# Residual additions in eight pieces, output products in two halves, filler matmuls in the preparation, and value products kept together on TensorE

**Trace summary.** How to read it: one execution, slowest core, us unless ns; L and a number is a source line. 1 busy time by engine, 2 the same in 40 slices (tenths; PEclk the granted TensorE clock), 3 DMA queues, 4 the chain that set the end, 5 groups by cost and what they waited for, 6 DMA issues and landing times.

```text
span 2769.0 us, 57252 instructions
## 1 busy us (share of the span) xinstructions
PE 2605.1 (94%) x21508; PEld 1594.4 (58%) x21508; DVE 2341.9 (85%) x4175; ACT 2073.0 (75%) x3887; POOL 1373.4 (50%) x1768
## 2 busy tenths in 40 slices
PE   4559999999997999999999999999999999999998
PEld 3349989999996445545445454554544545455453
DVE  3358888888886999999989899999998999989894
ACT  2248777887785688788877888878887788887786
POOL 2225555655552355454654545545465454554544
PEclk7579999999999899999999999999999999999999
DMA  2005475554556646465464654646546466464640
GB/s 72 1 31 166 162 191 178 182 181 162 177 173 172 115 71 122 65 112 111 67 115 62 117 103 73 122 62 115 106 71 120 65 113 110 68 118 72 103 86 17
DMA packets 315172, 299.58 MB, mean 108 GB/s; under 512 B 97174, under 2 KB 265516, under 8 KB 314668
## 3 DMA queue, kind: packets, MB, share of 16 engines
q1 hardware_dynamic: 313344, 295.55, 50.0%
q10 hardware_dynamic: 1552, 0.36, 0.1%
HBM read 175.27 MB, written 120.06 MB: 107 GB/s over the span
## 4 chain that ended last, share of the span: by engine, by line
PE 53%; ACT 5%; DMA 4%; issue 1%; DVE 0%; POOLq 0%; POOL 0%; ACTq 0%
PE t_y L1554 18%; PE t_r L1540 15%; PE t_a L1490 12%; ACT t_prob L1584 4%; PE t_a L1524 3%; PE t_r L1501 3%; DMA scr_m<-t_mrows 3%; DMA t_q<-scr_m 1%; ACT t_near L1593 1%; PE t_a L1510 0%; ACT t_mrows L1601 0%; POOLq L1310 0%; POOL t_prob L1727 0%; DVE t_mxd L1639 0%; DVE t_o L1678 0%
## 5 line engine op out<-in xcount | busy, mean ns | idle before, releaser
L1584 ACT ACTIVATE t_prob<-t_r 128x512 f32<-128x512 f32 (+1 forms) x2432 | 1255.7, 596 | 305.8 <-PE t_r L1540 300.5
L1632 DVE TENSOR_REDUCE t_mxc<-t_a 128x1 f32<-128x512 f32 (+3 forms) x1920 | 1130.2, 641 | 95.0 <-PE t_a L1490 86.7
L1540 PE MATMUL t_r<-t_q,t_k 109*128 109x128 bf16 (+4 forms) x4608 | 838.5, 275 | 25.5 <-DMA t_q<-scr_m 14.5
L1490 PE MATMUL t_a<-t_k,t_q 99*128 99x512 bf16 (+3 forms) x2560 | 661.7, 320 | 2.6 <-DVE t_mxc L1632 1.9
L1554 PE MATMUL t_y<-t_prob,t_v 128*32 128x512 f32 (+3 forms) x6144 | 626.5, 497 | 0.0
L1540 PEld LDWEIGHTS t_r<-t_q,t_k 102*128 102x128 bf16 (+1 forms) x4608 | 378.6, 98 | 321.3 <-ACT t_prob L1584 127.4
L1733 POOL TENSOR_SCALAR_AFFINE_SELECT t_near<-t_near 128x512 f32<-128x512 f32 x512 | 332.7, 655 | 449.0 <-ACT t_near L1593 449.0
L1727 POOL TENSOR_SCALAR_AFFINE_SELECT t_prob<-t_prob 128x512 f32<-128x512 f32 x512 | 322.1, 638 | 383.1 <-ACT t_prob L1584 382.3
L1490 PEld LDWEIGHTS t_a<-t_k,t_q 99*128 99x128 bf16 x2560 | 211.8, 99 | 293.3 <-DVE t_mxc L1632 208.2
L1593 ACT COPY t_near<-t_r 128x512 f32<-128x512 f32 x512 | 308.8, 605 | 66.3 <-PE t_r L1501 49.7
L1639 DVE TENSOR_REDUCE t_mxd<-t_near 128x8 f32<-128x1024 f32 x256 | 309.1, 1209 | 45.6 <-POOL t_near L1733 43.9
(11 more groups left out here) (197 smaller groups left out, 4092.4 us busy)
## 6 DMA issues: line engine op xcount, KB each, us to landing
t_q<-scr_q SPq DMA_DIRECT2D x384, 128.0 KB, 4.1
t_k<-scr_k SPq DMA_DIRECT2D x384, 128.0 KB, 6.6
scr_q<-j_part SPq DMA_DIRECT2D x96, 256.0 KB, 3.4
scr_k<-j_part SPq DMA_DIRECT2D x96, 256.0 KB, 2.6
scr_v<-j_v SPq DMA_DIRECT2D x32, 544.0 KB, 5.0
t_v<-scr_v SPq DMA_DIRECT2D x64, 272.0 KB, 8.2
p_x<-in_x SPq DMA_DIRECT2D x32, 512.0 KB, 4.3
scr_res<-j_x SPq DMA_DIRECT2D x32, 512.0 KB, 3.8
```

Of the source, the lines that this page charges most:

```text
L1490: mm = pe.matmul(abank[n % A_BANKS][:, x * w:(x + 1) * w], q_op[t % NG][0:KA, h0 + x, i * P:(i + 1) * P], k_op[t % NG][0:KA, h0 + x, k0:k0 ...
L1540: mm = pe.matmul(ring[n % RING_BANKS][:, s * w + lo:s * w + hi], k_op[g][0:deep, h0 + s, j * P:(j + 1) * P], q_op[g][0:deep, h0 + s, q0 + ...
L1584: nc.scalar.activation(prob[:, q % SLOTS, h0:h0 + m, 0:w], ring[n % RING_BANKS][:, 0:m * w].rearrange("p (h n) -> p h n", h=m), ACT.Exp).t ...
L1632: V.tensor_reduce(mxc[:, t % 2, k0 // 512, h0:h0 + m, i], abank[n % A_BANKS][:, 0:m * w].rearrange("p (h n) -> p h n", h=m), AX.X, ALU.max ...
```

**Old kernel.**

| what | value |
|---|---|
| median of 3 runs | 2775.09 us (2772.73 to 2786.11) |
| the profiled execution: its time, its span | 2771.08 us, 2769.0 us |
| TensorE (PE) busy | 2605.1 us, 94% of the span |
| VectorE (DVE) busy | 2341.9 us, 85% |
| ScalarE (ACT) busy | 2073.0 us, 75% |
| GpSimd (POOL) busy | 1373.4 us, 50% |
| TensorE's wait for the fill of `t_v`, once, at the start of `attend` | 9.7 us |
| TensorE's waits there for the DMA `t_q<-scr_m` | 14.5 us, 11 times, longest 2.3 us |
| stretches of `weigh` in the chain of waits, from 1481.29 to 1509.53 us | 10, seven of them of 8 records and three of 16 |

**Task.**

```python
def _L1_attn_ref(x, q_w, q_b, kv_w, kv_b, o_w, o_b):      # after layer 0, on the normalised x
    q, k, v = projections of x, split into NH heads of HD = 16
    att = jnp.einsum('bhqd,bhkd->bhqk', q, k) * (1.0 / np.sqrt(HD))
    att = att + build_alibi_bias(NH, Tx)[None]
    causal = jnp.tril(jnp.ones((Tx, Tx), dtype=bool))
    att = jnp.where(causal[None, None], att, -jnp.inf)
    att = jax.nn.softmax(att, axis=-1)
    y = jnp.einsum('bhqk,bhkd->bhqd', att, v)
    y = y.transpose(0, 2, 1, 3).reshape(Bx, Tx, Cx)
    return y @ o_w + o_b

x = L0_attn_x                                             # (16, 1024, 256) float32
xn = _layernorm(x, axis=-1)
x = x + _L0_attn_ref(xn, ...) + _L0_ffn_ref(xn, ...)      # three rounds of a small attention
xn = _layernorm(x, axis=-1)
x = x + _L1_attn_ref(xn, ...) + _L1_ffn_ref(xn, ...)
return x
```

**Modification.** In `prepare` a helper `fill(n)` issues n matmuls of 128x128 by 128x256 FP32 values into a bank that nothing reads, at six places of the order: one ahead of the rounds, and 6, 5, 3, 8 and 3 of them in each round. In `plan()` TensorE, when it has just done a `weigh`, takes the next able `weigh` if that ranks less than 0.1 of a group behind the best able piece; the first two of the four output pieces rank 0.45 of a group earlier and the last two 0.2 earlier. An output piece waits for the half of the attention result that it reads, and no longer for both. GpSimd's two additions for a residual piece are entries of their own in its order (eight of 1300 ns, where four of 2600 ns stood), and the wait for the fill of `t_v` stands ahead of the first `weigh` instead of ahead of all of TensorE's work in `attend`.

```diff
--- before.py
+++ after.py
@@ -317,7 +317,13 @@
                     mm = pe.transpose(b_turned[:, c * P:(c + 1) * P], raw[:, c // 4, c % 4 * P:(c % 4 + 1) * P], ident[:, :])
                 return mm
 
+            def fill(n):
+
+                for _ in range(n):
+                    pe.matmul(bank[7][:, 0:D], ones[:, :], wqkv[:, 0, 0, :], start=True, stop=True)
+
             pe.wait_ge(s_in, n_in)
+            pe.wait_ge(s_const, 4)
             pe.wait_ge(s_xn, 1)
             for k in range(DC):
                 for r in range(RT):
@@ -346,6 +352,7 @@
             mm.then_inc(s_lora_pe, 1)
             mean(1, 0)
             variance(1, 0)
+            fill(6)
             deviation(1, 0)
             for it in range(ROUNDS):
                 more = it + 1 < ROUNDS
@@ -362,7 +369,9 @@
                     pe.wait_ge(s_nrm[1], it + 1)
                     mean(1, it + 1)
                     variance(1, it + 1)
+                fill(6)
                 deviation(0, it)
+                fill(5)
                 pe.wait_ge(s_nrm[1], it + 1)
                 for half in range(2):
                     pe.wait_ge(s_qbd[half], it + 1)
@@ -371,13 +380,16 @@
                 products(kn[:, it % 2, :], qbd).then_inc(s_raw_pe, 1)
 
                 turn_back(2 * it + 1).then_inc(s_sc_pe, 1)
+                fill(3)
                 if more:
                     deviation(1, it + 1)
+                fill(8)
                 for half in range(2):
                     pe.wait_ge(s_pbd[half], it + 1)
 
                 products(vt[:, it % 2, :], pbd).then_inc(s_raw_pe, 1)
                 turn_back(2 * it + 2).then_inc(s_pv_pe, 1)
+                fill(3)
                 if it == 1:
                     pe.wait_ge(s_dif, 1)
                     pe.matmul(b_dif[:, 0:1], ones[:, :], dsum[:, 0:1], start=True, stop=True).then_inc(s_dif_pe, 1)
@@ -1180,7 +1192,7 @@
         streams["exp"] += [(t + at[x], "exp", t, x) for x in range(NP_)]
         streams["weigh"] += [(t + at[FIRST_PIECE[r // 2 * 2 + 2]] + lag, "weigh", t, r) for r in range(NQ)]
         if t % NG == NG - 1:
-            streams["out"] += [(t + 1.45 + 0.12 * h, "out", t // NG, h) for h in range(OUTS)]
+            streams["out"] += [(t + (1.0 if 2 * h < OUTS else 1.25) + 0.12 * h, "out", t // NG, h) for h in range(OUTS)]
     streams = {n: list(reversed(s)) for n, s in streams.items()}
     slot_freed, ring_freed = [], []
 
@@ -1210,7 +1222,8 @@
         if t % NG == 1 and c == 0:
             pl.order["SP"] += [("residual", t // NG, 0)]
             for x in range(OUTS):
-                pl.give("POOL", end + 8000, t + 0.6 + 0.25 * x, ("shift", t // NG, x), 2600)
+                for z in range(2):
+                    pl.give("POOL", end + 8000 + 3000 * (2 * x + z), t + 1.2 + 0.25 * x, ("shift", t // NG, 2 * x + z), 1300)
 
     def possible(kind, t, x):
         ready = 0.0
@@ -1240,8 +1253,8 @@
             if KEY_QUADS[x][0] == 0 and t + KEY_QUADS[x][1] > 0:
                 ready = max(ready, pl.when("swap", t, 0) if KEY_QUADS[x][1] else pl.when("swap", t - 1, 1))
         if kind == "out":
-            ready = max(ready, max(pl.when("ylow", NG * t + n, c) for n in (1, 3) for c in range(2)))
-            ready = max(ready, pl.when("shift", t, x))
+            ready = max(ready, max(pl.when("ylow", NG * t + n, 2 * x // OUTS) for n in (1, 3)))
+            ready = max(ready, pl.when("shift", t, 2 * x + 1))
         return ready + pl.HOP
 
     now, tiled = 0.0, False
@@ -1255,7 +1268,8 @@
             later += [max(e[0], pl.free[n]) + 1 for n, todo in pl.todo.items() for e in todo]
             now = min(z for z in later if z > now)
             continue
-        rank, kind, t, x = min(able)
+        stay = [e for e in able if tiled and e[1] == "weigh" and e[0] < min(able)[0] + 0.1]
+        rank, kind, t, x = min(stay or able)
         streams["max" if kind == "rows" else kind].pop()
         pl.order["PE"].append((kind, t, x))
         if (kind == "weigh") != tiled:
@@ -1378,6 +1392,7 @@
         y_step = {e: n + 1 for n, e in enumerate(e for e in ORDER["DVE"] if e[0] in ("swap", "invert", "scale", "back"))}
         y_parts = {(t, c): n + 1 for n, (t, c) in enumerate(e[1:] for e in ORDER["ACT"] if e[0] == "yhigh")}
         y_lows = {(t, c): n + 1 for n, (t, c) in enumerate(e[1:] for e in ORDER["POOL"] if e[0] == "ylow")}
+        shifts = {(t, x): n + 1 for n, (t, x) in enumerate(e[1:] for e in ORDER["POOL"] if e[0] == "shift")}
         pairs = {(t, i): n + 1 for n, (t, i) in enumerate(e[1:] for e in ORDER["DVE"] if e[0] == "reduce")}
         LOADS = 2 * NSLOT + 1
         SPLITS = 4
@@ -1513,9 +1528,8 @@
             def projected(b, x, n):
                 if b == 0 and x == 0:
                     pe.wait_ge(s_ow, 2)
-                for c in range(2):
-                    for t in (NG * b + 1, NG * b + 3):
-                        pe.wait_ge(s_yl, y_lows[t, c])
+                for t in (NG * b + 1, NG * b + 3):
+                    pe.wait_ge(s_yl, y_lows[t, 2 * x // OUTS])
                 free_slot(n)
                 for two in range(2):
                     q0 = (2 * x + two) * P
@@ -1546,6 +1560,8 @@
                 j, c, q0, w = KEY_QUADS[r]
                 if j == 0 and t + c > 0:
                     pe.wait_ge(s_y, y_step["swap", t, 0] if c else y_step["swap", t - 1, 1])
+                if t == 0 and r == 0:
+                    pe.wait_ge(s_set, 1)
                 if r in DIAGONAL:
                     pe.wait_ge(s_mask, len(DIAGONAL) * t + DIAGONAL.index(r) + 1)
                 else:
@@ -1556,7 +1572,6 @@
                                    start=(j == 0), stop=(r in LAST_QUAD))
                 mm.then_inc(s_pv, 1)
 
-            pe.wait_ge(s_set, 1)
             for e in ORDER["PE"]:
                 what, t, x = e
                 if what == "max":
@@ -1674,7 +1689,7 @@
 
             def summed(b, x, n):
                 dve.wait_ge(s_a, n + 1)
-                dve.wait_ge(s_shift, 2 * (OUTS * b + x + 1))
+                dve.wait_ge(s_shift, shifts[b, 2 * x + 1])
                 V.tensor_tensor(o[:, 2 * x:2 * x + 2, :].rearrange("p t n -> p (t n)"), abank[n % A_BANKS][:, :],
                                 res[:, 2 * x:2 * x + 2, :].rearrange("p t n -> p (t n)"), ALU.add).then_inc(s_au, 1)
 
@@ -1710,16 +1725,18 @@
         def _(pool):
             zero, never = pool.to_reg(0.0), pool.to_reg(BIG)
 
-            def shift(b, x):
-                n = 2 * (OUTS * b + x)
+            def shift(b, n):
+                x, z = divmod(n, 2)
                 mine = res[:, 2 * x:2 * x + 2, :]
-                pool.wait_ge(s_res, 32 * (b + 1))
-                if b == 0 and x == 0:
-                    pool.wait_ge(s_owin, 16 * N_OW)
-                pool.tensor_tensor(mine, mine, obias[:, :].rearrange("p (o n) -> p o n", o=1).to_broadcast([P, 2, D]),
-                                   ALU.add).then_inc(s_shift, 1)
-                pool.wait_ge(s_shift, n + 1)
-                pool.tensor_tensor(mine, mine, o[:, 2 * x:2 * x + 2, :], ALU.add).then_inc(s_shift, 1)
+                if z == 0:
+                    pool.wait_ge(s_res, 32 * (b + 1))
+                    if b == 0 and x == 0:
+                        pool.wait_ge(s_owin, 16 * N_OW)
+                    other = obias[:, :].rearrange("p (o n) -> p o n", o=1).to_broadcast([P, 2, D])
+                else:
+                    pool.wait_ge(s_shift, shifts[b, 2 * x])
+                    other = o[:, 2 * x:2 * x + 2, :]
+                pool.tensor_tensor(mine, mine, other, ALU.add).then_inc(s_shift, 1)
 
             def mask(t, r):
                 pool.wait_ge(s_e, exps(t, r))
```

**Effect.** Faster: a run takes 1.6% less time than it did.

The changed kernel takes 2735.16 us (median of 4, 2729.97 to 2737.67) against 2779.7 us (median of 4): the ratio is 0.9838, 95% interval 0.9806 to 0.987. The profiled execution has a span of 2727.9 us, 41.1 us less than the 2769.0 us before.

A forecast was written before the change was run, and what follows sets the result against it. The prediction took TensorE to bound the attention. Its terms, 35 + 12 + 5 + 3 = 55 us less about 10 us, led to 2730 us, range 2702 to 2760.

The forecast's parts named there:

- The kept value products: Attention: staying with the value products takes away 2 to 3 stretches a group, estimated at 35 us.
- the one from TensorE's own sequence to the kernel's time: Attention: TensorE is the limit, busy 490.18 us of 500, so what shortens its own sequence shortens the kernel.
- The price of a stretch: Attention: changes between value products and other matmuls cost TensorE about 0.22 us for a stretch of value products.
- the way to the other side: Longer value stretches starve ScalarE and VectorE, later TensorE; half-clock fillers delay rounds some 6 us; about 2790 us; slower 0.06.
- The residual additions: Split residual additions are off the path; they had no term in the sum.
- The fillers: Preparation: matmuls in TensorE's idle stretches may raise the clock; 4 us in each of three rounds, 12 us.
- The moved wait: Start: moving the wait for the filled values off it takes at most its 9.7 us, counted as 5.
- The early output products: Tail: output products that start on half the result shorten it by an estimated 3 us.
- The sum of 55 less 10 us: Whole kernel: terms sum to 55 us, less about 10 for orders fitting the chip worse than the plan believes.

**Why the prediction was right in its number and wrong in its main cause.**

The prediction was 2730 us, in a range of 2702 to 2760 us, and the kernel takes 2735 us. The number held; the largest term of its sum did not, and what carried the gain in its place was a part that the forecast had put at nothing. That the two came out alike is luck.

The main cause of the outcome is the new place of the residual additions in GpSimd's order, with the filler matmuls of the preparation second. With only the additions' ranks and spacing put back, all else as changed, the kernel took 2770.6 us in place of 2735.2; with only the output products put back it took 2730.7 us, and with only the rule to keep value products together taken out 2735.8 us. With the new place alone given to the kernel before it took 2759.5 us against 2777.9, and with the new place and the eight halves alone 2764.6 against 2779.1.

- **The kept value products, forecast at 35 us: they gave nothing measurable.** The step that failed is the one from TensorE's own sequence to the kernel's time. The price of a stretch (a run of value products with no other matmul between) was right: 0.22 us was forecast, and the traces show 0.12 to 0.14 us inside it and 0.10 us ahead of it. The stretches fell even further than forecast, from 622 to 419, 3 a group. But with the rule taken out (603 stretches) the span was 2728.3 us against 2727.9. With the rule ScalarE waited for logits for 270.8 us in place of 230.8, and TensorE's weight loads waited for ScalarE 118.6 us in place of 99.5, while the profile counts TensorE's matmuls as 98% busy in that stage: such waits don't show in that share. The forecast named this as the way to the other side. The waits fit it, at the size of the whole gain of the rule; that it is the way is argued from them and not shown by a run.
- The Trainium skill, "TensorEngine Tiling (Array Packing)", Key Properties, says that changing the tiling mode drains TensorE. By that the change costs time on the engine, and the traces agree with 0.12 to 0.14 us inside a stretch and 0.10 ahead of it; with 765 stretches in place of 419 the kernel took 2773.2 us. No run here shows a gain in the kernel's time below 603.
- **The residual additions, forecast to be off the path: this step failed too, and it is the main cause.** GpSimd is busy for half of the span, but its order is fixed ahead of time, and with the early ranks all additions stood ahead of the diagonal masks of the next sequence. The first of those masks came 17.8 us after the first addition before the change, 13.8 after it, and 18.5 with the ranks put back. A block of one sequence without a fall of the clock took 115.0 us before and 112.8 after. Of these 2.2 us, 1.4 lie in its third quarter, right behind the start of the additions (28.1 us before, 26.7 after, 26.7 with the new place alone); with the ranks put back the third quarter took 27.3 us and the fourth 28.4 in place of 26.5.
- **How the place acts is open.** With the ranks put back ScalarE waited 87.0 us for the diagonal products, but it waited only 33.9 us before the change, 49.2 after it, and 75.7 in the kernel without the rule to stay, which is as fast as the changed one: this wait doesn't follow the time. Moving the additions in `plan()` also changes TensorE's order, at 1165 of 5760 places for the new place alone, and no run parts the two.
- **The parts don't add up one by one.** Putting the old place back costs 35 us; the new place alone gives 18 us (four unsplit) or 14 us (eight halves). A part of the difference is that the rest of the change makes the attention longer where the additions stand at their old place: its 16 blocks took 1826.7 us before, 1839.7 with the rule to stay and the old place, and 1851.0 with the early outputs beside them; 2, 4 and 6 of the 14 inner blocks of these three had a fall of the clock, at 2 to 3 us each, so that is some of it. Which part of the change does that was not found.
- **The fillers, forecast at 12 us: about 15 in the preparation.** The clock between 80 and 120 us rose from 0.59 to 0.84, the score products took 1.96 us in place of 3.64, and the next stage starts at 157.7 us, with the fillers alone left out at 172.4 us. The median of the whole kernel was 8 us longer without them (2743.5 us). The Trainium skill, "TensorE: Matmul & The Clock Gate", What's actually happening, calls the throttled clock the default that activity releases; the trace agrees, with fillers that fed no output taking the clock up.
- **The moved wait, forecast at 5 us: less than 1.** The trace before put 9.7 us at the start of the attention down to the fill of `t_v`; with the wait moved behind it 8.9 us are still there. VectorE began the fill only at 885.12 us, 0.6 us before TensorE's first matmul, because it too stood idle at the change of stage: what ended the wait was not what had made it long.
- **The early output products, forecast at 3 us at the tail: nothing for the kernel.** The time from the last logits to the end did fall from 21.2 to 17.9 us, but with the old outputs the kernel took 2730.7 us, no more than with the early ones: the 16 blocks ahead of the tail are 3.8 us longer with them, 2.0 of it in the last block.
- The sum of 55 less 10 us met the measured 41 to 44 us because a term that was left out (24 us in the blocks) stood in for one that did not come (35 us).

What stays open beside the way: the place alone gained 18 or 14 us, less than the 26 us that the attention gained in the profiled execution of the whole change. Part of this is the clock: it fell to half in 7 and 9 of 14 blocks against 4 of 14, each at about 3 us. Why it falls more often there was not found.

**What to carry to other kernels.**

When several engines run from one fixed order, a low-priority piece on an engine that is half idle need not be free: where it stands decides when the pieces behind it come. A saving on the limiting engine that works by doing like work together can starve its consumers for as long as it saves; look at what they wait for, and take the rule out by itself before crediting it. The engine that is said to end a wait may have started late itself: see what it was doing until then. And before a wait is taken as the way of a gain, look whether it follows the time in all kernels at hand, the fast ones too. A predicted total that comes true proves none of its terms.

**What the runs showed of the hardware.**

In the attention, where TensorE is busy throughout, one wait of 2.00 us for a DMA was followed, 1.4 us later, by a clock of 0.52 for 3.4 us (2.4 GHz to 1.2 GHz). Blocks of one sequence with such a fall were about 3 us longer. In that execution waits of 1.79 to 2.22 us in six blocks were followed by a fall, and waits of 1.73 and 1.89 us in two others by none. This makes the time of one and the same code vary from block to block: 113.3 or 116.3 us.

A change from the logit matmuls (bf16, over all 128 columns of the array) to the value products (FP32, in four column groups of 32) and back cost TensorE about 0.22 us here: 0.10 us ahead of the value products (0.32 us from a logit matmul's start to theirs, where another matmul starts after 0.22) and 0.12 to 0.14 us within their stretch. Which of the two differences costs it, no run here parts.
